# First FFN of a two-layer Flamingo block: second products 512 and 256 columns wide for six experts, upper parts of the values on ScalarE

## The edit

For experts 0 to 5 (units 0 to 11) the second products take the form of the second FFN. The 512 sums of an expert, in two halves of 256, are added to a running sum of 512 columns with one instruction, and behind expert 5 the two halves are added to each other. Experts 6 and 7 keep three products of 256. For all 16 units of the first FFN, the upper part of the values is made by ScalarE, behind its split of weights, in place of VectorE; and VectorE makes the lower part of the values behind its split of weights, in place of ahead of it.

```diff
+WIDE_EXPERTS = E0 - 2
-        x_rows = sb("x_rows", [P, D])
-        xs = x_rows[:]
+        x_rows = sb("x_rows", [P, 2 * D])
+        xs, xs_low = x_rows[:, 0:D], x_rows[:, D:2 * D]
+        x_low = xs_low
...
             def down0(v):
...
-                down_together(v, v, ps_o[expert % 2][:, 0:D], part == 0, part == PER_EXPERT0 - 1)
+                if expert < WIDE_EXPERTS:
+                    pe.wait_ge(w_lo, v + 1)
+                    multiply_down(v, CHUNKS, split[:, v % SPLIT_SLOTS], ps_o[expert % 2], part == 0,
+                                  part == PER_EXPERT0 - 1)
+                else:
+                    down_together(v, v, ps_o[expert % 2][:, 0:D], part == 0, part == PER_EXPERT0 - 1)
...
+            def upper_hidden0(v):
+                act.wait_ge(act_done, v + 1)
+                if v >= HID_SLOTS:
+                    act.wait_ge(down_done, v - HID_SLOTS + 1)
+                nc.scalar.activation(hid_hi[:, v % HID_SLOTS], hid[:, v % 2], ACT.Copy).then_inc(hid0_hi_done, 1)
...
                 for u in split_in(v):
                     upper_weights(u)
+                upper_hidden0(v)
...
-            def split_hidden0(v):
-                dve.wait_ge(act_done, v + 1)
-                if v >= HID_SLOTS:
-                    dve.wait_ge(down_done, v - HID_SLOTS + 1)
-                link(nc.vector.tensor_copy(hid_hi[:, v % HID_SLOTS], hid[:, v % 2]))
+            def lower_hidden0(v):
+                dve.wait_ge(hid0_hi_done, v + 1)
                 lower_hidden(v, CHUNKS)
...
             def add_expert(e):
                 dve.wait_ge(down_done, PER_EXPERT0 * (e + 1))
-                nc.vector.scalar_tensor_tensor(xs, ps_o[e % 2][:, 0:D], comb0[:, e:e + 1], xs, ALU.mult, ALU.add
-                                               ).then_inc(added, 1)
+                width = 2 * D if e < WIDE_EXPERTS else D
+                nc.vector.scalar_tensor_tensor(x_rows[:, 0:width], ps_o[e % 2][:, 0:width], comb0[:, e:e + 1],
+                                               x_rows[:, 0:width], ALU.mult, ALU.add).then_inc(added, 1)
                 dve.wait_ge(added, e + 1)
+                if e == WIDE_EXPERTS - 1:
+                    link(nc.vector.tensor_tensor(xs, xs, xs_low, ALU.add))
...
+            nc.vector.memset(xs_low, 0.0)
...
             for v in range(FIRST1):
-                split_hidden0(v)
                 if v == FIRST1 - 2:
                     add_expert(E0 - 3)
                 for u in split_in(v):
                     lower_weights(u)
+                lower_hidden0(v)
```

More of the change, by code:

```diff
@@ L116, in flamingo_kernel @@
         rstd_on_all = sb("rstd_on_all", [P, S])
-        x_low = sb("x_low", [P, D])
         score_sum = sb("score_sum", [P, KD])
@@ L205, in flamingo_kernel @@
         b2_hi, b2_lo = sem("b2_hi"), sem("b2_lo")
+        hid0_hi_done = sem("hid0_hi_done")
         w_hi, w_lo, sh_hi, sh_lo = (sem(n) for n in ("w_hi", "w_lo", "sh_hi", "sh_lo"))
@@ L761, in _ @@
             dve.wait_ge(var_ready, 3)
-            nc.vector.tensor_scalar(x_low[:], xs, mean_var[:, 0:1], None, ALU.subtract).then_inc(x_low_ready, 1)
+            nc.vector.tensor_scalar(x_low, xs, mean_var[:, 0:1], None, ALU.subtract).then_inc(x_low_ready, 1)
             dve.wait_ge(x_low_ready, 1)
```

## The program it belongs to

```python
def _L0_ffn_ref(inputs, gate_w, gate_b, w1, b1, w2, b2):     # 8 experts, D = 256, F = 1024, top 2
    gate_probs = softmax(x @ gate_w + gate_b)
    weights, selected = top_k(gate_probs, 2)                 # normalised, then scattered into comb[n, 8]
    h = gelu(einsum('nd,edf->enf', x, w1) + b1)
    expert_out = einsum('enf,efd->end', h, w2) + b2
    return einsum('ne,end->nd', comb, expert_out)            # all 8 experts are computed

x = x + tanh(g_xattn[0]) * xattn_0(layernorm(x), ctx)
x = x + tanh(g_ffn[0])   * L0_ffn(layernorm(x))              # "first FFN": the change is here
x = x + tanh(g_xattn[1]) * xattn_1(layernorm(x), ctx)
x = x + tanh(g_ffn[1])   * L1_ffn(layernorm(x))              # 64 experts of 176, and a shared one
```

## Baseline

| what | value |
|---|---|
| time, median of 3 (lowest to highest) | 149.68 us (149.47 to 150.19) |
| the profiled execution: its own time, its span | 148.34 us, 146.4 us |
| PE busy, share of the span | 141.5 us, 97% |
| DVE busy | 112.0 us, 76% |
| ACT busy | 92.8 us, 63% |
| chain that ended last: PE | 96% |
| between 20 and 60 us: PE busy in each 10 us | 10.00 us |
| between 20 and 60 us: DMA share | 0.99 to 1.01 |
| between 14 and 64 us: ScalarE's split of weights waited for DMA | 4.2 us in 7 waits, the longest 1.0 |

### Profiler output for the unedited kernel

How to read it: one execution, slowest core, us unless ns; L and a number is a source line. 1 busy time by engine, 2 the same in 40 slices (tenths; PEclk the granted TensorE clock), 3 DMA queues, 4 the chain that set the end, 5 groups by cost and what they waited for, 6 DMA issues and landing times.

```text
span 146.4 us, 2911 instructions; the slowest of 8 cores (145.6 to 146.4 us)
## 1 busy us (share of the span) xinstructions
PE 141.5 (97%) x1098; PEld 135.3 (92%) x1098; DVE 112.0 (76%) x198; ACT 92.8 (63%) x173; POOL 4.9 (3%) x14
## 2 busy tenths in 40 slices
PE   7989999999999999979999999999999999999992
PEld 7979999999999999967999999999999999999992
DVE  0447999979997887864689987698777767777762
ACT  3157976657777677718669865867665566666330
POOL 2101400000000000010100000000000000000000
PEclk9999999999999999999999999999999999999999
DMA  4999999999999999999999999999999999500001
GB/s 118 209 318 342 316 342 345 329 338 365 351 325 340 360 337 333 346 313 327 345 345 327 345 358 336 336 356 338 342 349 336 345 356 328 187 0 0 0 4 36
DMA packets 6721, 41.80 MB, mean 286 GB/s; under 512 B 748, under 2 KB 1332, under 8 KB 2100
## 3 DMA queue, kind: packets, MB, share of 16 engines
q1 hardware_dynamic: 6480, 41.36, 84.1%
q10 hardware_dynamic: 228, 0.27, 0.7%
HBM read 41.49 MB, written 0.13 MB: 284 GB/s over the span
## 4 chain that ended last, share of the span: by engine, by line
PE 96%; DVE 2%; issue 0%; ACT 0%; DVEq 0%
PE ps_up L310 47%; PE ps_o L349 14%; PE ps_o L351 7%; PE ps_o L338 6%; PE ps_o L339 6%; PE ps_o L340 6%; PE ps_up L276 3%; PE ps_up L324 2%; PE ps_m L372 1%; PE ps_a L386 1%; PE ps_up L454 1%; PE ps_o L397 1%; PE ps_up L444 0%; PE ps_up L418 0%; PE ps_a L447 0%; PE ps_up L407 0%
## 5 line engine op out<-in xcount | busy, mean ns | idle before, releaser
L310 PE MATMUL ps_up<-xt,weights_sb 128*128 128x128 f32 x592 | 71.9, 275 | 0.0
L310 PEld LDWEIGHTS ps_up<-xt,weights_sb 128*128 128x128 f32 x592 | 69.0, 192 | 0.9
L609 DVE TENSOR_TENSOR split<-weights_sb,split 128x1024 fp32r<-128x1024 f32 x38 | 46.2, 1220 | 2.3 <-ACT split L485 2.2
L485 ACT ACTIVATE split<-weights_sb 128x1024 fp32r<-128x1024 f32 x38 | 40.1, 1057 | 4.2 <-DMA weights_sb<-in_w_pairs 4.2
L349 PE MATMUL ps_o<-split,hid_hi 128*128 128x512 f32 x84 | 31.8, 413 | 0.0
L619 DVE TENSOR_TENSOR hid_lo<-hid,hid_hi 128x512 fp32r<-128x512 f32 (+1 forms) x38 | 26.0, 685 | 1.6 <-ACT hid_hi L495 1.0
L518 ACT ACTIVATE act_sb<-ps_up 128x512 f32<-128x512 f32 x21 | 12.5, 595 | 17.6 <-PE ps_up L310 17.6
L351 PE MATMUL ps_o<-split,hid_lo 128*128 128x256 f32 x84 | 23.4, 279 | 0.0
L684 DVE TENSOR_TENSOR hid<-act_sb,comb_t 128x512 f32<-128x512 f32 x21 | 14.5, 691 | 10.7 <-ACT act_sb L518 10.7
L507 ACT ACTIVATE hid<-ps_up,packed 128x128 f32<-128x128 f32 x60 | 17.1, 369 | 8.7 <-PE ps_up L310 8.5
L338 PE MATMUL ps_o<-split,hid_hi 128*128 128x256 f32 x68 | 20.3, 298 | 0.0
(11 more groups left out here) (151 smaller groups left out, 85.2 us busy)
## 6 DMA issues: line engine op xcount, KB each, us to landing
weights_sb<-in_w_pairs SPq DMA_DIRECT2D x36, 1024.0 KB, 25.8
weights_sb<-in_w_pairs SPq DMA_DIRECT2D x2, 512.0 KB, 27.8
sh_up_sb<-in_w_sh_up SPq DMA_DIRECT2D x1, 768.0 KB, 28.2
weights_sb<-in_w_first SPq DMA_DIRECT2D x1, 512.0 KB, 6.6
weights_sb<-in_w_last SPq DMA_DIRECT2D x1, 512.0 KB, 23.7
sh_down_sb<-in_w_sh_down SPq DMA_DIRECT2D x1, 384.0 KB, 29.2
packed<-in_pack ACTq DMA_DIRECT2D x1, 190.0 KB, 3.6
packed<-in_pack SPq DMA_DIRECT2D x1, 128.0 KB, 3.4
```

The lines of the kernel that those rows point to most:

```text
L310: m = nc.tensor.matmul(dst[:, c * S:(c + 1) * S], up_of(v)[:, k, c * P:(c + 1) * P], (xr_t if v == 0 else xt)[:, k, :], start=k == 0, stop ...
L485: nc.scalar.activation(split[:, v % SPLIT_SLOTS, 0, :], down_of(v), ACT.Copy).then_inc(w_hi, 1)
L609: nc.vector.tensor_tensor(split[:, slot, 1, :], down_of(v), split[:, slot, 0, :].bitcast(F32), ALU.subtract).then_inc(w_lo, 1)
```

## Measured

New time over old: 1.0061, so slower.

The kernel became slower: 150.77 us median against 149.69, a ratio of 1.0061 with a 95% interval of 1.0045 to 1.0077, about 0.9 us. The time lies outside the predicted range, on the other side of no change.

The account below looks back on a forecast made before the run. The prediction took TensorE to bound both FFNs, with the other moves off the path. Saving 0.4 to 0.5 us over 12 units from 149.69 us gave 149.2 us, range 148.5 to 150.0.

Parts of the forecast that it names:

- Two products per chunk in place of three: First FFN, second products: same number of columns, so only 0.03 to 0.04 us saved a unit, 0.4 to 0.5 over 12.
- TensorE alone bounds the stage: First FFN: waits run from matmul to matmul, PE busy in all of each 10 us between 20 and 60 us.
- over 1 us of reserve: Step with weights' split at 48.51: values ready at about 51.5 us, the second products needing them begin behind 52.8.
- ScalarE's added work: First FFN: ScalarE, 63% busy, gains about 0.62 us a unit, claimed to be off the path.
- The wider sums: First FFN, an expert's sums: a longer addition that TensorE doesn't wait for; the last two experts stay narrow.
- The strongest way to the other side: Values late in seven steps where ScalarE waits for DMA, 2 us in all, 151.3 us; slower by over 0.5%: chance 0.12.

## Review

### Why the prediction was wrong

The main cause: in the first FFN the weights land only just ahead of their use, and the change put the upper and lower parts of the values behind a split of weights that waits for them, and made the sums longer that already stood behind it. TensorE then waits, and pays more than the wider products save. With 1 MB of weights left out ahead of these units, so that they land early, the same change was faster than the kernel before with the same left out (ratios to before 0.9951, 0.9932 to 0.9971, and 0.9981, 0.9961 to 1.0002); with all weights it was slower, 1.0061 (1.0045 to 1.0077). The first pair ran on a chip where the kernel before took 148.59 us, the last where it took 149.69.

- *Two products per chunk in place of three save 0.03 to 0.04 us a unit, 0.4 to 0.5 us in all.* Right. With early weights a unit takes 3.17 to 3.20 us against 3.22, from unit 3 to unit 15 the stage takes 38.44 us against 38.87, and the kernel gains 0.3%, about 0.45 us.
- *TensorE alone bounds the stage.* This held in the one trace that was read, and only just. DMA was as full: share 0.99 to 1.01 from 20 to 60 us. In a second trace of the same kernel the split of unit 9's weights began on core 4 at 40.63 us, 1.8 us later than in the first (38.79), and the kernel before lost 0.24 us there. The Trainium skill, Perfetto Trace Analysis, "Identifying the Most-Contended Engine", has DMA judged by its use of HBM bandwidth, as occupancy of 16 engines misleads. The Trainium skill, HBM Reference, "Specifications (TRN2)", puts a core's share at about 358 GB/s when both cores of a pair stream. The first trace agrees: from 20 to 60 us core 4 loaded at 337 to 356 GB/s in each 10 us.
- *The parts of the values have over 1 us of reserve, by the step with the longest wait for weights.* This step failed. The step that it took, with unit 12's weights, had the longest wait (0.96 us; it was not the latest), and it was read on the slowest core alone. The tight steps are others. In step 7, which splits the values of unit 7, two units of weights are split ahead of them: there TensorE waited up to 0.9 us for them. By the first trace the reserve of step 8 on that core, with the addition, was 0.3 to 0.4 us: the split of unit 9's weights at 38.79, and then 1.06, 1.22, 0.69 and 0.74 us, make 42.5, and the products of unit 8 were due at 41.37 + 1.79 = 43.16, less what the wider products gain by then, about 0.3. On core 6 of the same trace there was none: 39.39 and the same lengths make 43.10, and the products were due at 40.42 + 1.95 = 42.37. So by the same sum, an estimate, the trace that the prediction was read from had the wait in it, on a core that ends earlier. Core 4, then core 6:

```profile
38.79 1.06 ACT L485 ACTIVATE split<-weights_sb 128x1024 fp32r<-128x1024 f32 x1 [0.79 <-DMA weights_sb<-in_w_pairs]
...
41.37 1.79 PE ps_up L310 x16
...
39.39 1.06 ACT L485 ACTIVATE split<-weights_sb 128x1024 fp32r<-128x1024 f32 x1 [1.04 <-DMA weights_sb<-in_w_pairs]
...
40.42 1.95 PE L310 MATMUL ps_up<-xt,weights_sb 128*128 128x128 f32 x16
```

With the values' parts made ahead of the splits, the loss fell from 0.61% to 0.23% (ratio 1.0023, 0.9991 to 1.0055, which still overlaps the interval of the whole change); with them moved alone, narrow products kept, the kernel lost 0.38% (1.0038, 1.0009 to 1.0067). ScalarE's added work by itself did not cost time: it is the same in the whole change with early weights, which gained.
- *The wider sums lengthen an addition that TensorE doesn't wait for.* This step failed as well. An expert's first products wait until the expert two before it is added, and the addition stands behind a split of weights that waits for its load. It grew from 0.48 to 0.74 us, and 0.42 us more behind expert 5. The products and sums without the move of the values lost 0.28% (1.0028, 1.0003 to 1.0054) where 0.3% was to be gained; with the additions ahead of the split of weights the ratio was 0.9988 (0.9966 to 1.0009), though on another chip.
- *The strongest way to the other side: the values late in seven steps by 0.3 us each, 151.3 us.* The mechanism was right for the values, but it left out the sums, and its size was wrong: in the trace of the change a core waits once to three times, by 0.2 to 0.9 us. A wait sets TensorE back and so gives the next units their reserve again: cores 0, 2, 5 and 6 waited ahead of unit 7 and not ahead of unit 8, cores 3 and 7 the other way round. The same coupling explains why undoing the order in step 7 alone gained nothing (1.0055, 1.0032 to 1.0078): TensorE came that much earlier to the sums ahead of unit 8, and waited there, 0.6 to 1.4 us on all eight cores.

Open: whether the change also makes the weights land later. In its trace unit 9's split began at 39.2 to 40.2 us, on three cores without a wait for the weights; in the two traces of before at 38.6 to 40.6, always after such a wait. Single executions can't settle it. Open too is how much of the step from 1.0061 to 0.9951 comes from the chip: the change with all its weights did not run where the kernel before took 148.59 us.

### What to carry to other kernels

Where the engine that bounds a stage and the load of its data need nearly the same time, a faster product is worth only what the reserve between landing and use allows. Read that reserve for every step and core, and in more than one execution. Look through each in-order queue for work that doesn't need the load but stands behind an instruction that does: values that are ready, sums that free a bank. Put it ahead; here that was worth about 0.4% for the values, and as much for the sums in a form with the products alone (the latter by ratios from two chips).

### What the runs showed of the hardware

In one execution of the kernel before, the eight cores, all at a DMA share of 0.98 to 1.02 between 20 and 40 us, got the same 1 MB of weights up to 2 us apart: each core's split had waited for them, and it began at 38.57 us on one core and at 40.63 on another, though the cores had begun the stage within 0.8 us of each other (12.19 to 12.98 us, counted on each core from its own start). And time saved ahead of such a landing was not kept: with the order undone in step 7 alone, the wait ahead of unit 7 went, and the ratio stayed at 1.0055 (1.0032 to 1.0078) against 1.0061.
